# A two-layer graph convolution on one core: another order of the work ahead of the first step

## What was changed

The weights are turned into `ps_u` instead of `ps_x`, and ScalarE copies them out instead of VectorE; the first part of `wl_part` is also ScalarE's. VectorE begins the search without them and starts the batch-norm factors after its third round. The products of the bias row and the turning of the found keys come behind the turning of step 0's node rows in TensorE's order, and VectorE's `split_bias` and `make_weights` come behind its part of step 0's nodes. The clears of `all_next_i`, `zeros` and `ones_f` go to GpSimd, `left_over(0)` goes into step 3, `before` ahead of the search, and the loads of the whole key arrays behind the loads of the nodes of steps 2 and 3. Left out here are the declaration of `w_copied` and a list of semaphores from which each layer now takes only those that it uses.

```diff
--- before.py
+++ after.py
             L.sems["rows_gathered"] = [sem(f"rows_gathered_{n}_{s}") for s in range(2)]
@@ -325,12 +328,13 @@
             sp.wait_ge(v_split, 1)
             for k in range(3):
                 sp.dma_start(v_rows[k:k + 1, :, :], v_part[0:1, k, :, :]).then_inc(v_moved, 16)
-            sp.wait_ge(next_cleared, 1)
-            sp.dma_start(all_src_i[:], src.rearrange("(p w) -> p w", w=W8)).then_inc(all_loaded, 16)
-            sp.dma_start(all_dst_i[:], dst.rearrange("(p w) -> p w", w=W8)).then_inc(all_loaded, 16)
-            sp.dma_start(all_next_i[0:P8 - 1, :], dst[1:E - W8 + 1].rearrange("(p w) -> p w", w=W8)).then_inc(all_loaded, 16)
-            sp.dma_start(all_next_i[P8 - 1:P8, 0:W8 - 1],
-                         dst[E - W8 + 1:E].rearrange("(p w) -> p w", p=1)).then_inc(all_loaded, 16)
+            def load_all():
+                sp.wait_ge(next_cleared, 2)
+                sp.dma_start(all_src_i[:], src.rearrange("(p w) -> p w", w=W8)).then_inc(all_loaded, 16)
+                sp.dma_start(all_dst_i[:], dst.rearrange("(p w) -> p w", w=W8)).then_inc(all_loaded, 16)
+                sp.dma_start(all_next_i[0:P8 - 1, :], dst[1:E - W8 + 1].rearrange("(p w) -> p w", w=W8)).then_inc(all_loaded, 16)
+                sp.dma_start(all_next_i[P8 - 1:P8, 0:W8 - 1],
+                             dst[E - W8 + 1:E].rearrange("(p w) -> p w", p=1)).then_inc(all_loaded, 16)
 
             for L in layers:
                 if L.n == 1:
@@ -364,6 +368,8 @@
                 step(1, 1)
                 step(2, 0)
                 step(3, 1)
+                if L.n == 0:
+                    load_all()
                 with sp.Fori(4, LAST - 1, 2) as i:
                     step(i, 0)
                     step(i + 1, 1)
@@ -438,6 +444,9 @@
 
             load_windows(0)
             load_windows(1)
+            nc.gpsimd.memset(all_next_i[:], N).then_inc(next_cleared, 1)
+            nc.gpsimd.memset(zeros[:], 0.0)
+            nc.gpsimd.memset(ones_f[:], 1.0).then_inc(next_cleared, 1)
 
             for L in layers:
                 if L.n == 1:
@@ -505,7 +514,7 @@
             pe.wait_ge(dve_setup, 1)
             for n in range(2):
                 for k, w in enumerate((wa_raw[:, n, 0:C], wa_raw[:, n, C:2 * C], wb_raw[:, n, :])):
-                    last = nc.tensor.transpose(ps_x[:, n, k * C:(k + 1) * C], w, ident[:])
+                    last = nc.tensor.transpose(ps_u[:, n, k * C:(k + 1) * C], w, ident[:])
             last.then_inc(w_turned, 1)
 
             def turn_found(s):
@@ -520,14 +529,16 @@
             def sum_faults():
 
                 pe.wait_ge(faults_counted, 1)
+                pe.wait_ge(next_cleared, 2)
                 nc.tensor.matmul(ps_x[0:1, 0, SUB:SUB + 2 + 2 * SETS], ones_f[:], faults[:], start=True,
                                  stop=True).then_inc(found_turned, 1)
 
-            turn_found(0)
-            pe.wait_ge(v_made, 1)
-            for n in range(2):
-                last = nc.tensor.matmul(ps_z[0:1, n, 0:C], bn_t[:, n:n + 1], wb_t[:, n, :], start=True, stop=True)
-            last.then_inc(v_made, 1)
+            def bias_products():
+
+                pe.wait_ge(v_made, 1)
+                for n in range(2):
+                    last = nc.tensor.matmul(ps_z[0:1, n, 0:C], bn_t[:, n:n + 1], wb_t[:, n, :], start=True, stop=True)
+                last.then_inc(v_made, 1)
 
             for L in layers:
                 n = L.n
@@ -631,12 +642,15 @@
                         node_sums(i, slot, 1)
                     edge_sums(i, slot, 1)
 
+                turn_nodes(0, 0)
+                if n == 0:
+                    pe.wait_ge(L["xh_made"], HALVES)
+                    turn_found(0)
+                    bias_products()
+                    pe.wait_ge(wl_made, 3)
+                node_first_products(0, 0)
                 if n == 0:
                     pe.wait_ge(index_made, 4)
-                turn_nodes(0, 0)
-                if n == 0:
-                    pe.wait_ge(wl_made, 1)
-                node_first_products(0, 0)
                 turn_nodes(1, 1)
                 if n == 0:
                     pe.wait_ge(wp_made, 1)
@@ -694,6 +708,10 @@
         def _(act):
             act.wait_ge(act_setup, 1)
             nc.scalar.activation(bn_t[:], bn_u[:], ACT.Sqrt).then_inc(act_setup, 1)
+            act.wait_ge(w_turned, 1)
+            for k, w in enumerate((wl_t, wr_t, wb_t)):
+                nc.scalar.activation(w[:], ps_u[:, :, k * C:(k + 1) * C], ACT.Copy).then_inc(w_copied, 1)
+            nc.scalar.activation(wl_part[:, :, 0, :], ps_u[:, :, 0:C], ACT.Copy).then_inc(wl_made, 1)
 
             for L in layers:
                 n = L.n
@@ -965,6 +983,8 @@
 
                 if i < 3:
                     mark_rows(i + 2)
+                elif i == 3:
+                    left_over(0)
                 elif i == 4:
                     for s in range(2, SETS):
                         place_windows(s)
@@ -990,46 +1010,44 @@
                 elif i == LAST - 4:
                     choose_path()
 
-            dve.wait_ge(weights_loaded, 16 * 16)
-            V.tensor_scalar(bn_u[:], cols[:, :, 4], BN_EPS, None, ALU.add).then_inc(act_setup, 1)
-            dve.wait_ge(w_turned, 1)
-            for n in range(2):
-                for k, w in enumerate((wl_t, wr_t, wb_t)):
-                    last = V.tensor_copy(w[:, n, :], ps_x[:, n, k * C:(k + 1) * C])
-            link(last)
-
+            V.tensor_scalar(before[:], diff_iota[:], 0.0, None, ALU.is_lt)
             for part in range(3):
                 pack(0, part)
             for r in range(ROUNDS):
                 take_max(0, r)
                 take_out(0, r)
+                if r == 2:
+                    dve.wait_ge(weights_loaded, 16 * 16)
+                    V.tensor_scalar(bn_u[:], cols[:, :, 4], BN_EPS, None, ALU.add).then_inc(act_setup, 1)
             unpack(0)
 
-            link(V.tensor_copy(wl_part[:, :, 0, :], wl_t[:]))
+            dve.wait_ge(wl_made, 1)
             V.tensor_tensor(wl_part[:, :, 1, :], wl_t[:], wl_part[:, :, 0, :].bitcast(F32),
-                            ALU.subtract).then_inc(wl_made, 1)
-            fill_tables(0)
+                            ALU.subtract).then_inc(wl_made, 2)
             dve.wait_ge(act_setup, 2)
             link(V.reciprocal(bn_u[:], bn_t[:]))
             link(V.tensor_tensor(bn_s[:], bn_u[:], cols[:, :, 1], ALU.mult))
             link(V.tensor_tensor(bn_u[:], bn_s[:], cols[:, :, 3], ALU.mult))
             V.tensor_tensor(bn_t[:], cols[:, :, 2], bn_u[:], ALU.subtract).then_inc(v_made, 1)
-            for n in range(2):
-                V.tensor_tensor(wd_t[:, n, :], wl_t[:, n, :], wr_t[:, n, :], ALU.subtract)
-                last = V.tensor_scalar(wp[:, n, :], wb_t[:, n, :], bn_s[:, n:n + 1], None, ALU.mult)
-            last.then_inc(wp_made, 1)
-            dve.wait_ge(v_made, 2)
-            link(V.tensor_tensor(v_row[:], ps_z[0:1, :, 0:C], bb_row[:], ALU.add))
-            link(V.tensor_copy(v_part[0:1, 0], v_row[:]))
-            link(V.tensor_tensor(v_rest[0:1, 0], v_row[:], v_part[0:1, 0], ALU.subtract))
-            link(V.tensor_copy(v_part[0:1, 1], v_rest[0:1, 0]))
-            link(V.tensor_tensor(v_rest[0:1, 1], v_rest[0:1, 0], v_part[0:1, 1], ALU.subtract))
-            V.tensor_copy(v_part[0:1, 2], v_rest[0:1, 1]).then_inc(v_split, 1)
-            V.memset(all_next_i[:], N).then_inc(next_cleared, 1)
-            V.memset(ones_f[:], 1.0)
-            V.memset(zeros[:], 0.0)
-            V.tensor_scalar(before[:], diff_iota[:], 0.0, None, ALU.is_lt)
-            left_over(0)
+            fill_tables(0)
+
+            def make_weights():
+
+                dve.wait_ge(w_copied, 3)
+                for n in range(2):
+                    V.tensor_tensor(wd_t[:, n, :], wl_t[:, n, :], wr_t[:, n, :], ALU.subtract)
+                    last = V.tensor_scalar(wp[:, n, :], wb_t[:, n, :], bn_s[:, n:n + 1], None, ALU.mult)
+                last.then_inc(wp_made, 1)
+
+            def split_bias():
+
+                dve.wait_ge(v_made, 2)
+                link(V.tensor_tensor(v_row[:], ps_z[0:1, :, 0:C], bb_row[:], ALU.add))
+                link(V.tensor_copy(v_part[0:1, 0], v_row[:]))
+                link(V.tensor_tensor(v_rest[0:1, 0], v_row[:], v_part[0:1, 0], ALU.subtract))
+                link(V.tensor_copy(v_part[0:1, 1], v_rest[0:1, 0]))
+                link(V.tensor_tensor(v_rest[0:1, 1], v_rest[0:1, 0], v_part[0:1, 1], ALU.subtract))
+                V.tensor_copy(v_part[0:1, 2], v_rest[0:1, 1]).then_inc(v_split, 1)
 
             for L in layers:
                 n = L.n
@@ -1157,6 +1175,9 @@
                         messages(i + 1, 1 - slot)
 
                 turn(0, 0)
+                if n == 0:
+                    split_bias()
+                    make_weights()
                 turn(1, 1)
                 place(0, 0)
                 messages(0, 0)
```

(7 more changed lines are left out.)

## The computation

```python
def _edgeconv(x, src, dst, wa, ba, g, be, rm, rv, wb, bb):
    x_i = x[dst]
    x_j = x[src]
    m = jnp.concatenate([x_i, x_j - x_i], axis=-1)
    m = jax.nn.relu(m @ wa.T + ba)
    m = (m - rm) * (g * jax.lax.rsqrt(rv + BN_EPS)) + be
    m = m @ wb.T + bb
    return jax.ops.segment_sum(m, dst, num_segments=x.shape[0])

h = _edgeconv(x, src, dst, w1a, ...)
h = jax.nn.relu(h)
h = h / jnp.maximum(jnp.linalg.norm(h, axis=-1, keepdims=True), NORM_EPS)
y = _edgeconv(h, src, dst, w2a, ...)
x = _layernorm(x + y, axis=-1)
```

## The kernel as it stood

| what | value |
|---|---|
| time, median of 3 runs | 1667.66 us (1666.87 to 1670.04) |
| the profiled execution | 1667.57 us, of it 1665.7 us in the span of the profile |
| PE busy | 1590.3 us (95%) |
| DVE busy | 1494.7 us (90%) |
| ACT busy | 1227.9 us (74%) |
| POOL busy | 1021.3 us (61%) |
| chain that ended last, by engine | PE 90%, DMA 2%, POOL 2%, DVE 2%, issue 2%, SPq 1% |
| first of 40 slices (41.6 us each), busy tenths | PE 1, DVE 6, ACT 0, POOL 2 |
| second slice | PE 8, DVE 6, ACT 4, POOL 6 |

### Its profile

The page is one execution under the profiler, slowest core; times in us unless marked ns, Lnnn a source line. Parts: engine busy times, 40 slices in busy tenths (PEclk is TensorE's granted clock), DMA queues, the critical chain, the costliest instruction groups (busy, mean ns, idle before and its releaser), DMA issues.

```text
span 1665.7 us, 47075 instructions
## 1 busy us (share of the span) xinstructions
PE 1590.3 (95%) x14502; PEld 1507.1 (90%) x14502; DVE 1494.7 (90%) x6587; ACT 1227.9 (74%) x2884; POOL 1021.3 (61%) x1071
## 2 busy tenths in 40 slices
PE   1899999999999999999979999999999999999995
PEld 1799999999999999999969999999999999999995
DVE  6698989999999998999849999999999999999996
ACT  0466666666666666666638888888888888888886
POOL 2677666666666666666536666666666666666661
PEclk9999999999999999999989999999999999999998
DMA  2565555555555555555537777777777777777774
GB/s 51 157 193 177 175 172 173 176 175 175 177 177 176 176 170 176 174 176 176 165 121 229 240 241 239 239 240 242 240 242 240 243 240 242 236 245 240 241 241 136
DMA packets 215908, 330.93 MB, mean 199 GB/s; under 512 B 30030, under 2 KB 198224, under 8 KB 215847
## 3 DMA queue, kind: packets, MB, share of 16 engines
q1 hardware_dynamic: 181671, 259.50, 47.1%
q0 software_dynamic: 34176, 70.80, 15.9%
HBM read 227.17 MB, written 103.02 MB: 198 GB/s over the span
## 4 chain that ended last, share of the span: by engine, by line
PE 90%; DMA 2%; POOL 2%; DVE 2%; issue 2%; SPq 1%; ACT 0%; DVEq 0%; POOLq 0%
PE ps_z L592 20%; PE ps_u L566 16%; PE ps_z L602 15%; PE ps_x L547 10%; PE ps_e L555 7%; PE ps_g L539 7%; PE ps_e L577 7%; PE ps_e L556 7%; PE ps_e L574 2%; POOL gathered L453 2%; DMA x_in<-in_x_dram 1%; DMA gathered<-h_dram,edge_idx 1%; DVE packed L895 0%; DVE found L890 0%; ACT y_out L751 0%
## 5 line engine op out<-in xcount | busy, mean ns | idle before, releaser
L453 POOL DMA_INDIRECT gathered<-in_x_dram,edge_idx x524 | 514.2, 981 | 295.5 <-issue 136.8
L453 POOL DMA_INDIRECT gathered<-h_dram,edge_idx x524 | 495.2, 945 | 308.0 <-PE ps_g L539 152.2
L592 PE MATMUL ps_z<-wp,act_t 128*128 128x128 f32 x3144 | 438.1, 276 | 0.5 <-ACT act_t L729 0.3
L592 PEld LDWEIGHTS ps_z<-wp,act_t 128*128 128x128 f32 x3144 | 393.8, 192 | 1.3 <-ACT act_t L729 1.1
L566 PE MATMUL ps_u<-x_part,wl_part 128*128 128x384 f32 x1572 | 369.1, 370 | 5.5 <-DVE x_part L1047 3.7
L602 PE MATMUL ps_z<-msg_part,onehot 128*128 128x128 bf16 x4716 | 349.2, 219 | 3.7 <-DVE msg_part L1067 3.7
L751 ACT ACTIVATE y_out<-y_sum,shift,rinv 128x128 f32<-128x128 f32 x786 | 343.9, 493 | 0.9 <-DVE shift L1126 0.9
L602 PEld LDWEIGHTS ps_z<-msg_part,onehot 128*128 128x128 bf16 x4716 | 308.2, 98 | 11.0 <-DVE onehot L1055 4.4
L566 PEld LDWEIGHTS ps_u<-x_part,wl_part 128*128 128x128 f32 x1572 | 283.0, 189 | 20.5 <-DVE x_part L1047 4.5
L1047 DVE TENSOR_TENSOR x_part<-ps_x,x_part 128x384 fp32r<-128x384 f32 x524 | 264.3, 546 | 7.6 <-ACT x_part L711 7.6
L711 ACT ACTIVATE x_part<-ps_x 128x384 fp32r<-128x384 f32 x524 | 227.9, 493 | 27.7 <-PE ps_x L547 27.5
(11 more groups left out here) (127 smaller groups left out, 2071.9 us busy)
## 6 DMA issues: line engine op xcount, KB each, us to landing
x_in<-in_x_dram SPq DMA_DIRECT2D x131, 384.0 KB
h_dram<-y_out SPq DMA_DIRECT2D x131, 384.0 KB, 2.5
x_in<-h_dram SPq DMA_DIRECT2D x131, 384.0 KB, 4.7
res_in<-in_x_dram SPq DMA_DIRECT2D x131, 384.0 KB
out_dram<-y_out SPq DMA_DIRECT2D x131, 384.0 KB, 3.0
gathered<-in_x_dram,edge_idx POOLq DMA_INDIRECT x524
gathered<-h_dram,edge_idx POOLq DMA_INDIRECT x524
all_src_i<-in_src_dram SPq DMA_DIRECT2D x1, 488.3 KB
```

What stands on the lines that cost most here:

```text
L453: nc.gpsimd.indirect_dma_start(out=gathered[:, slot, k, :], out_offset=None, in_=IN[L.n], in_offset=bass.IndirectOffsetOnAxis(ap=edge_idx[ ...
L592: nc.tensor.matmul(ps_z[0:PN, s, t * C:(t + 1) * C], act_t[:, slot, at:at + PN], wp[:, n, :], start=(t == 0), stop=False)
```

## Measured

The edit hardly moved the run time (-0.42%).

| | before | after |
|---|---|---|
| time, median of 4 runs | 1668.08 us (1666.87 to 1670.04) | 1661.18 us (1660.40 to 1662.17) |
| the profiled execution | 1667.57 us, span 1665.7 | 1660.40 us, span 1658.5 |

The ratio of the times is 0.9958, with a 95% interval of 0.9941 to 0.9975: the kernel is faster by 6.9 us, with 4.2 to 9.8 us inside the interval.

The account below looks back on a forecast made before the run. One serial chain ahead of the first steps was taken to bind, then busy TensorE carries the gain. Node turning moves from 62.77 to 55.1 us, 7.7 us: 1667.66 becomes 1660.0, range 1657.0 to 1664.0.

Parts of the forecast that it names:

- The search starts 2 us earlier, the index table comes near 35.8 us.: Ahead of the first steps: with weight copies on ScalarE, key packing starts near 14, moving the table from 37.85 us.
- the estimate of 14: At the start of VectorE's search: the window that key packing waits for was estimated to be there near 14 us.
- The first edge turn comes near 43.9 us, waiting for the gathers.: From index table to first edge turn: 8 us instead of 12.5, making that turn 6.5 us earlier than 50.39.
- From there to the third edge turn 10.85 us, bound by the next gathers, as before.: From first edge turn to the late one (61.24 us before): the 10.85 us stay, ending near 54.7.
- The wait of 0.88 us for step 2's node rows goes.: Behind the late edge turn: key arrays queued after two more node loads remove this wait; node turning starts near 55.1.
- The rival: key arrays moving during the first steps hold up step 4's node rows and the gathers, 1671.8 us.: Steps 0 to 4: node rows cost 5.7 us, 1.01 us gather wait repeats in six steps; slower by over 0.2%, chance 0.04.

## Looking back

### Why the prediction held, and which of its steps failed

The main cause of the gain is that the chain ahead of the first steps is shorter, and that TensorE is busy behind them (62.01 of the 62.85 us from 57.15 to 120 us), so that the gain is carried to the end. The chain is VectorE's search for the keys, the index table, the gathers of the first steps, and TensorE's turning of the gathered rows (the edge turns) and of the node rows (the node turns). VectorE begins its search for the keys at 13.45 us instead of 16.23, because ScalarE copies the turned weights. With the copies, and the addition for the batch norm, put back on VectorE ahead of the search, the table came 3.05 us later, the node turn of step 5 2.92, and the kernel took 1663.76 us instead of 1661.18. Undone alone, this is the largest piece of the 5.86 us that are gained by the node turn of step 5. With the whole key arrays loaded first again that turn came 2.25 us later (1662.8 us); with the order behind the search put back (found keys and bias row ahead of step 0's nodes on TensorE; bias split, weights and clears ahead of them on VectorE) it came 0.91 us later (1661.17 us, no difference in the time). The pieces are not independent: with the last two both put back it came 4.38 us later, and only 1.48 us of the 5.86 were left (1665.41 us against 1668.16 of before on the same chip). These 1.48 us hold, beside the early search, the batch-norm factors, which the changed kernel makes ahead of the index table; no run undoes those.

- **Faster, to 1660.0 us, with 1657.0 to 1664.0 as range.** It is faster, 1661.18 us. The gain was forecast as 7.7 us (by its own terms the sum gives 7.4: 43.9, 10.85 and the 0.65 us that the kernel before has from the third edge turn to the node turn, without the wait there, are 55.4 and not 55.1) and is 6.9 by the medians; up to step 5 it is 5.86, so the forecast comes nearer to the time than its steps do by some luck. The rest lies within the scatter of executions: in the profiled pair about 0.9 us comes between 1004 and 1208 us, where the execution of before has a wait of 0.8 us for one late gather.
- **The search starts 2 us earlier, the index table comes near 35.8 us.** The mechanism is right and the size was too small: packing started at 13.45 and the table ended at 34.71, 3.14 us earlier. The window that the search waits for had landed by then, 0.55 us before the estimate of 14.
- **The first edge turn comes near 43.9 us, waiting for the gathers.** It came at 43.84, behind a wait of 3.53 us for them, but that the time was met so closely is luck: the table was 1.1 us earlier than forecast, and the way from it to the edge turn took 9.13 us where 8 were forecast. That the turn is 6.55 us earlier (3.14 of them the table's) is also not worth as much further on: with the order behind the search put back it came at 45.32, and of these 1.48 us only 0.30 were left at step 2 and 0.91 at step 5.
- **From there to the third edge turn 10.85 us, bound by the next gathers, as before.** This step failed: it took 12.70 us (43.84 to 56.54), and the 1.85 us are what the node turn of step 2 misses against the forecast (56.99 against 55.1). The forecast had taken the stretch from a trace in which the gathers of step 1 were there when TensorE wanted them: its second edge turn, at 54.27, waited for nothing, 6.8 us after their last issue had begun, and only the third waited 1.01 us. In the changed kernel the third waits for nothing and the second binds: from the first edge turn to the second it takes 6.24 us instead of 3.88, with a wait of 0.94 us for the next four gathers, and from there to the third 6.46 instead of 6.97. With the wait before the first edge turn filled by 12 idle products, so that the clock stayed at 1.00 to 50 us, the second edge turn still stood until 50.31 us, 2.69 us behind its work, and the third came at 56.04. So the second landing sets the time there, and the clock adds little to it: in the changed kernel the granted clock was 0.50 from 45 to 54 us, after 3.53 us without work, and the stretch took 12.70 us; with the wait filled it took 12.26, still 1.41 above the forecast. The 0.44 us between the two are the part which filling the wait gives back, though the clock was at 0.50 from 52 to 54 us there too, so a clock that stays up throughout could be worth more. The Trainium skill, "TensorE: Matmul & The Clock Gate", Part 1, lists an idle state of this clock at 1.2 GHz and a busy one at 2.4 GHz; the trace agrees, its settled stretches read 0.50 or 1.00.
- **The wait of 0.88 us for step 2's node rows goes.** It went: no node turn of the changed kernel waits for node rows from 57 to 120 us. But the place of the key arrays is worth more than this wait. With the arrays first again no node turn waited for node rows, and yet 2.25 us were lost: the first gathers landed 0.86 us later, and the stretch from the first edge turn to the third, mostly at half clock, took 14.09 us instead of 12.70. How much of this is the clock stays open, as the node rows, queued at 41.08 us, are estimated to have landed at 58.3 or later (they took 17.20 us in the kernel before), less than a microsecond ahead of their turn at 59.23. Where the order behind the search was put back too, the wait returned with 1.74 us, and the clock fell behind it, which made step 2 1.7 us longer (7.68 instead of 5.98).
- **The rival: key arrays moving during the first steps hold up step 4's node rows and the gathers, 1671.8 us.** The node rows were in time and the pace from step 2 on is 5.98 us a step. Only the gathers of steps 0 and 1 were waited for, and those of step 1 cost 0.94 us, or 2.69 where TensorE's clock stayed up.

What stays open is why step 1's gathers land 5.5 us after their last issue began while those of step 0 took 4.2: node loads and key arrays share the transfers with them at that time (332 GB/s from 42 to 44 us). With the order behind the search put back the key arrays were queued from 44.11 us instead of 40.96, a node load moved as well, and the same gathers took 6.9 us; that fits a sharing of the transfers but doesn't show it, as no run was made without the key arrays.

### What to carry to other kernels

Work that gates the first index, the first load or the first weight belongs ahead of work that only has to be ready later; what is cut from that chain is kept to the end only if the engine that bounds the steps is full from then on. When a stage is pulled ahead, take the next stage's length from its own inputs (here the second set of gathers), not from the old trace, where those inputs were there when they were wanted. Large loads for a check belong behind the loads that the first steps need, and a run that undoes one piece shows what it is worth beside the others, not alone: here 2.92 us for the early search undone alone, against 1.48 where the other pieces were put back.

### What the runs showed of the hardware

The granted clock of the profile read 1.00 up to 64 us in the kernel before and up to 44 us in the kernel after, yet the same twelve products with `act_t` took 2.90 us at 47.70 in the kernel before and 1.60 us at 38.71 in the kernel after. The first row is the kernel before, the second the kernel after, each from its timeline:

```profile
47.70 2.90 PE L592 MATMUL ps_z<-wp,act_t 128*128 128x128 f32 x12
```

```profile
38.71 1.60 PE L603 MATMUL ps_z<-wp,act_t 128*128 128x128 f32 x12 [0.59 <-DVE wp L1039]
```

The same shows between two executions: six products with `x_part` took 2.29 us at 34.80 in the kernel after, under a reading of 1.00, and 2.29 us at 34.73 in the run with 12 idle products, under a reading of 0.50 (34 to 36 us). So ahead of 50 us in these traces the length of equal instructions tells the level, and the column doesn't always. The Trainium skill, "TensorE: Matmul & The Clock Gate", under "Seeing it yourself", warns not to trust single clock events of a trace fully; here a reading of 1.00 stood over rows of either length.

A set of four gathers took between 4.2 us (39.59 to 43.84, kernel after) and 6.9 us (44.23 to 51.15, with the order behind the search put back) from the start of its last issue to the edge turn that had waited for it, with the node loads and key arrays under way.
